# Turning both adjacency matrices on VectorE, with earlier loads and a joint layer in two halves

## The chip, the cores and the metric

One core of a Trainium2 chip runs the whole program. TensorE (PE) does the matrix products, its weight loads are listed as PEld; VectorE (DVE), ScalarE (ACT) and GpSimd (POOL) do the elementwise work, and SyncE (SP) issues all DMAs. The metric is the device time of one execution in microseconds.

## The reference

Sixteen graphs of 512 nodes with 128 features pass through four graph layers; after each one stands a layer norm of input plus output. Constants, biases and the like are left out here:

```python
def ref(x, adj):                       # x (16, 512, 128), adj (16, 512, 512), symmetric pattern only
    # layer 0: h = (eps*x + adj @ x) @ W1 + b1 (512 wide); rms norm; silu; @ W2 + b2
    x = layernorm(x + L0(x, adj))
    # layer 1: d = (rowsum(adj) + 1e-5)**-0.5;  (d adj d) @ (x @ weight) + bias
    x = layernorm(x + L1(x, adj))
    # layer 2: five groups of at most 25 of the first nodes ("joints"), two graph convolutions,
    #          both with relu, 128 -> 256 -> 128, summed with softmax weights
    x = layernorm(x + L2(x, adj))
    # layer 3: layer norm, A = rsqrt(colsum) adj rsqrt(rowsum);  softplus(xn @ W_self + (I - A) xn @ W_neigh)
    x = layernorm(x + L3(x, adj))
```

The products with `adj` need it with the neighbours on the partitions, that is turned against the way it lies in memory. Layers 1 and 3 need its row sums, layer 3 its column sums too.

## The kernel before

Everything is float32. The 16 graphs are taken as 8 pairs, and each engine runs the same list of 9 passes (t = 0 to 8). Pass t does layer 0 of pair t and layers 1 to 3 of pair t-1; at t = 2 to 7 it also ends the softplus and the last norm of pair t-2 (`softplus_sum`, `softplus_stats`, `result`), and the last pass, t = 8, has no layer 0. The order on every engine is the order of the code, and semaphores alone tie the engines together. A name ending in `_ps` counts what PE has put into PSUM, one ending in `_sb` what another engine has put into SBUF. Slot s (0 or 1) is a graph within its pair, and `q` is t's parity, by which buffers alternate.

The adjacency of a pair gets turned in two ways. **Slot 0** is loaded by `load` in one DMA in its plain layout, and PE transposes it in 16 blocks of 128 x 128 (`transpose_adjacency`, L523, four blocks to a PSUM bank), between the products of layer 1; ACT copies every bank to `adjT` and sums its rows on the way, which gives the column sums (L925). **Slot 1** is loaded twice: by `load_runs` into `adjR`, in 512-byte pieces placed so that transposes of 32 x 32 make a whole turned matrix, which DVE does in one instruction (`turn`, L1080), and by `load_rows` into `adjn[1]` for the row sums; ACT then sums the turned matrix (`column_sums`, L933). `adjn` and `adjR` exist once per slot and once in all, and are filled for the next pair when this pair's joint matrices are done (`ahA_sb`, in `load_and_store`). Slot 1's layouts are filled by four DMAs each, one for every 32 partitions.

On PE a pass goes: layer 1's neighbour products (`neighbours1`, L530), its projection (`project1`, L567), layer 0's neighbour products (`neighbours0`, L550, and `diagonal0`, L558), degrees of the joints (L712), layer 0's hidden layer (`hidden`, L583), with layer 2 between its parts (first product L784, second L817), layer 0's second product (`project0`, L615), and layer 3 (`values_rest`, L648, `neighbours3`, L672, `self3`, L684). In layer 2 the ten small products L784 of both halves of 128 hidden units write bank 5; DVE adds the bias (L1304) and takes the relu (L1308), and L817 waits for `hg_sb`. `values_rest` waits for `r2_sb`, which DVE raises after it has added the fused result of layer 2.

## Time and profile before

| | us |
|---|---|
| median of 3 runs | 483.5 |
| lowest and highest | 482.11, 484.58 |
| the profiled execution | 483.27 |
| its span, first to last instruction | 481.3 |

| engine | busy us | share of the span |
|---|---|---|
| PE | 449.6 | 93% |
| DVE | 384.1 | 80% |
| POOL | 287.8 | 60% |
| ACT | 221.4 | 46% |

A row of a timeline has a start, a length, the engine, the line, what is written from what, and a count; in square brackets stand the idle time before it and who ended it. Matmuls overlap, so that their lengths run a little into the next row: on PE the starts are what to read. Every float32 matmul is listed as two. A row of the waits has who waited for whom, us in total, times, and the longest. Pass t = 4 runs from 212.85 to 267.67 us, counted from the first `neighbours1`; passes 2 to 6 look alike to 0.01 us.

### The profile page before, as it was taken

The numbers are of one execution on the slowest core, as the hardware profiler recorded it, in microseconds if no ns is written. First come the engines' busy times: TensorE is split into PE (matmuls) and PEld (weight loads), VectorE is DVE, ScalarE is ACT, GpSimd is POOL, SyncE is SP. The second block draws the span as 40 slices with busy tenths as digits, with TensorE's granted clock in tenths as the row PEclk, the third lists the DMA queues.
The fourth block names the chain that finished last, engine by engine and source line by source line (L and its number), as shares of the span: only waits on it lengthen the run. The fifth ranks groups of instructions, "written<-read, shape, count | busy, mean of one in ns | idle before, by whom it ended". The sixth has DMA issues, their size and how long they took to land.

```text
span 481.3 us, 8413 instructions
## 1 busy us (share of the span) xinstructions
PE 449.6 (93%) x2898; PEld 359.1 (75%) x2898; DVE 384.1 (80%) x1213; ACT 221.4 (46%) x421; POOL 287.8 (60%) x402
## 2 busy tenths in 40 slices
PE   8688899999999999999999999999999999998890
PEld 5357568977699678987689677987689776995590
DVE  2587857987799798987799788987799878966766
ACT  3245467335753558326753358325754248403011
POOL 1144856555874769645894668646894559645522
PEclk9899999999999999999999999999999999999987
DMA  8969200920069001930059001950049001000012
GB/s 189 191 171 227 52 1 9 245 55 1 28 157 167 0 2 44 230 79 1 11 153 187 1 0 46 202 107 0 3 131 211 10 0 45 1 1 1 0 33 56
DMA packets 50799, 36.67 MB, mean 76 GB/s; under 512 B 5705, under 2 KB 42822, under 8 KB 50758
## 3 DMA queue, kind: packets, MB, share of 16 engines
q1 hardware_dynamic: 50758, 36.15, 35.6%
q8 instruction: 23, 0.38, 0.4%
q14 instruction: 18, 0.15, 0.1%
HBM read 31.94 MB, written 4.19 MB: 75 GB/s over the span
## 4 chain that ended last, share of the span: by engine, by line
PE 72%; DVE 17%; issue 4%; DMA 2%; POOL 1%; SPq 1%; ACT 0%; POOLq 0%; DVEq 0%; ACTq 0%
PE bank L672 12%; PE bank L530 10%; PE bank L583 10%; PE bank L550 9%; PE bank L615 5%; PE bank L817 4%; PE bank L592 3%; DVE hT L1201 3%; PE bank L567 3%; PE bank L684 3%; PE bank L648 3%; PE bank L558 3%; DVE x L1206 3%; PE bank L523 2%; DMA adjR<-adj 2%
## 5 line engine op out<-in xcount | busy, mean ns | idle before, releaser
L615 PE MATMUL bank<-w,hT 128*128 128x128 f32 x512 | 65.0, 278 | 3.8 <-ACT hT L1007 3.8
L583 PE MATMUL bank<-aggT,w 128*128 128x512 f32 x128 | 61.8, 606 | 3.9 <-DVE hT L1224 3.2
L615 PEld LDWEIGHTS bank<-w,hT 128*128 128x128 f32 x512 | 61.3, 194 | 4.4 <-ACT hT L1007 4.4
L530 PE MATMUL bank<-adjT,x1s 128*128 128x512 f32 (+2 forms) x144 | 61.3, 547 | 3.1 <-DVE x1s L1415 3.1
L672 PE MATMUL bank<-vs,adjT 128*128 128x128 f32 x512 | 61.6, 276 | 0.0
L1007 ACT ACTIVATE hT<-hT,rmsc 128x512 f32<-128x512 f32 x64 | 42.6, 713 | 36.9 <-DVE hT L1201 36.9
L672 PEld LDWEIGHTS bank<-vs,adjT 128*128 128x128 f32 x512 | 59.6, 193 | 0.0
L1668 POOL TENSOR_TENSOR x1b<-x,bl 128x512 f32<-128x512 f32 x16 | 27.9, 1742 | 36.3 <-DVE x L1410 36.3
L960 ACT ACTIVATE hT<-bank,b1c 128x512 f32<-128x512 f32 x56 | 40.6, 724 | 14.9 <-PE bank L583 14.9
L550 PE MATMUL bank<-adjT,xin 128*128 128x384 f32 (+2 forms) x192 | 47.4, 392 | 0.0
L1201 DVE TENSOR_TENSOR hT<-hT,bank 128x512 f32<-128x512 f32 x64 | 41.1, 672 | 0.7 <-PE bank L602 0.7
L962 ACT ACTIVATE sqT<-bank,b1c 128x512 f32<-128x512 f32 x56 | 40.8, 729 | 0.0
L583 PEld LDWEIGHTS bank<-aggT,w 128*128 128x128 f32 x128 | 21.3, 190 | 21.7 <-issue 9.1
L1482 POOL TENSOR_TENSOR scal<-pw,half 128x8 f32<-128x8 f32 (+1 forms) x16 | 36.5, 2278 | 1.3
L1482 POOL TENSOR_TENSOR rs<-mv,half 128x4 f32<-128x4 f32 x32 | 35.3, 1102 | 2.5
L550 PEld LDWEIGHTS bank<-adjT,xin 128*128 128x128 f32 x192 | 30.7, 196 | 7.1 <-issue 1.3
L530 PEld LDWEIGHTS bank<-adjT,x1s 128*128 128x128 f32 x144 | 23.5, 191 | 16.1 <-issue 11.0
L948 ACT ACTIVATE vs<-pre 128x512 f32<-128x512 f32 x16 | 10.0, 629 | 53.9 <-DVE pre L1454 53.9
L1109 DVE SCALAR_TENSOR_TENSOR r<-bank,scal,x1b 128x128 f32<-128x128 f32 x64 | 18.2, 345 | 19.4 <-PE bank L567 18.8
L1546 POOL TENSOR_TENSOR adjD<-adjT,epsI 128x512 f32<-128x512 f32 x16 | 20.1, 1276 | 16.0 <-ACT adjT L925 8.6
L942 ACT ACTIVATE aggT<-bank 128x512 f32<-128x512 f32 x16 | 9.6, 597 | 41.5 <-PE bank L558 41.5
L1088 DVE TENSOR_REDUCE sums<-adjn_both 128x2 f32<-128x1024 f32 (+1 forms) x17 | 21.3, 1260 | 7.9 <-DMA adjn_both<-adj 7.9
(154 smaller groups left out, 1000.1 us busy)
## 6 DMA issues: line engine op xcount, KB each, us to landing
adjR<-adj SPq DMA_DIRECT2D x32, 256.0 KB, 8.4
adjn_both<-adj SPq DMA_DIRECT2D x32, 256.0 KB, 7.7
adjn_both<-adj SPq DMA_DIRECT2D x7, 1024.0 KB, 5.8
xin<-x SPq DMA_DIRECT2D x8, 256.0 KB, 6.6
xin<-x SPq DMA_DIRECT2D x32, 64.0 KB, 6.1
out<-yout SPq DMA_DIRECT2D x8, 256.0 KB, 2.3
out<-yout SPq DMA_DIRECT2D x32, 64.0 KB, 1.8
adjn_both<-adj SPq DMA_DIRECT2D x2, 512.0 KB, 4.9
```

Of the source, the lines that this page charges most:

```text
L530: last = mm(bank[3 + s][:, lo * P:hi * P], x1s[r][s][:, j, :], adjT[r][s][:, j, lo * P:hi * P], start=(j == 0), stop=(j == NB - 1))
L550: mm(b[:, lo:hi], xin[q][s][:, j, :], adjT[q][s][:, j, lo:hi], start=(j == 0), stop=False)
L583: mm(hidden_bank(s, k)[:, :], w1[:, k * P:(k + 1) * P], aggT[s][:, :], start=True, stop=True).then_inc(hid_ps, 1)
L615: last = mm(b[:, i * P:(i + 1) * P], hT[s][:, k, i * P:(i + 1) * P], w2[:, k, :], start=(k == 0 and i == 0), stop=(k == HB - 1 and i == NB ...
L672: last = mm(bank[s][:, i * P:(i + 1) * P], adjT[r][s][:, j, i * P:(i + 1) * P], vs[s][:, j, :], start=(j == 1 and i == 0), stop=(j == 0 an ...
L960: A(hT[s][:, k, :], hidden_bank(s, k)[:, :], ACT.Identity, bias=b1c[:, k:k + 1]).then_inc(hid_sb, 1)
L962: A(sqT[s][:, k, :], hidden_bank(s, k)[:, :], ACT.Square, bias=b1c[:, k:k + 1]).then_inc(sq_sb, 1)
L1007: A(hT[s][:, k, :], hT[s][:, k, :], ACT.Silu, scale=rmsc[:, k:k + 1]).then_inc(silu_sb, 1)
L1088: V.tensor_reduce(sums[q][:, 0, s, lo:hi], adjn[s][:, lo:hi, :], AX.X, ALU.add).then_inc(rowsum_sb, 1)
L1201: V.tensor_tensor(hT[s][:, k, :], hT[s][:, k, :], bank[1][:, :], ALU.mult).then_inc(norm_sb, 1)
L1482: G.tensor_tensor(out_, in_, half[0:in_.shape[0], 0:n], ALU.pow).then_inc(what, 1)
L1668: G.tensor_tensor(x1b[q][s][:, :, :], x1[s][:, :, :], bl1[:, :].rearrange("p (o d) -> p o d", o=1).to_broadcast([P, NB, D]), ALU.add).then ...
```

## The change

- `adjR` exists once per slot. From the second pair on, both slots are loaded as runs and as rows and turned by DVE, one `turn` after the other at the head of its pass; ACT's `column_sums` runs for both. PE transposes only the first pair, both slots of it, and for this pair the second graph is loaded in the plain layout in one DMA.
- SP no longer waits for the joint matrices. The runs and `x` of the next pair are issued once both turns are done, the rows once row sums and degrees are. Outputs of both slots are stored by four DMAs each from the second pair on.
- DVE's row sums of slot 1 (two halves, L1088) move from beside `turn` and `l1_residual` to just before the joint degrees and before `add_squares(0)`; `zero_sums` moves behind `add_squares(1)`.
- Layer 2's first product writes bank 5 for one half and bank 6 for the other and raises `hg_ps` after each; DVE's bias and relu run per half (`joint_layer`), the first half before `result` of slot 1, the second behind it.
- `values_rest` no longer waits for `r2_sb`.
- `x1` now lies in `r0`. In the first pass the order of PE, DVE and ACT is written anew: transposes of slot 1 before slot 0's diagonal, degrees and joint matrices earlier, DVE's squares of slot 0 after the joint degrees.

```diff
@@ -127,7 +127,7 @@
...
         adjn = [adjn_both[:, s, :, :] for s in range(2)]
-        adjR = sb("adjR", [P, RUNS, P])
+        adjR = two("adjR", [P, RUNS, P])
...
@@ -149,7 +149,7 @@
...
-        x1 = two("x1", [P, NB, D])
+        x1 = r0
...
@@ -440,44 +436,47 @@
...
+                sp.dma_start(adjn[1][:, :, :], graph(adj, 1)).then_inc(adj_in[0][1], 16)
                 sp.dma_start(w1[:, :], l0_w1).then_inc(w1_in, 16)
                 sp.dma_start(b1c[:, :], l0_b1.rearrange("(k p) -> p k", p=P)).then_inc(w1_in, 16)
-                load_runs(0, 1)
-                load_x1(0, 1)
+                sp.dma_start(xin[0][1][:, :, :], graph(x, 1)).then_inc(x_in[0][1], 16)
                 sp.dma_start(con[:, P:], consts[:, P:]).then_inc(con_in, 16)
-                load_rows(0, 1)
                 for dst, src in l0_loads:
                     sp.dma_start(dst, src).then_inc(l0_in, 16)
...
+                if pair == 0:
+                    sp.dma_start(graph(out, g), yout[s][:, :, :]).then_inc(y_out[s], 16)
+                    return
+                for a in range(QB):
+                    sp.dma_start(rows(out, g, a), yout[s][part(a), :, :]).then_inc(y_out[s], 16)
+
+            for t in range(PAIRS):
+                n, q = t + 1, (t + 1) % 2
+                if n < PAIRS:
+                    if t:
+                        sp.wait_ge(turn_sb, 2 * t)
+                    for s in range(2):
+                        load_runs(q, s, 2 * n + s)
+                    for s in range(2):
+                        load_x(q, s, 2 * n + s)
+                    sp.wait_ge(deg_ps, t + 1)
+                    sp.wait_ge(rowsum_sb, 3 * t + 3)
+                    for s in range(2):
+                        load_rows(q, s, 2 * n + s)
+                if t >= 2 and n < PAIRS:
+                    for s in range(2):
+                        store(2 * t - 4 + s, t - 2, s)
+            for s in range(2):
+                store(2 * (PAIRS - 3) + s, PAIRS - 3, s)
             for pair in (PAIRS - 2, PAIRS - 1):
                 for s in range(2):
                     store(2 * pair + s, pair, s)
-            sp.wait_ge(y_out[0], 16 * PAIRS)
-            sp.wait_ge(y_out[1], 16 * QB * PAIRS)
+            for s in range(2):
+                sp.wait_ge(y_out[s], 16 + 16 * QB * (PAIRS - 1))
...
@@ -505,22 +504,18 @@
...
+                def transpose_adjacency(s, j):
...
+                    if s == 0 and j == NB // 2:
+                        pe.wait_ge(adj_in[0][0], 16)
+                    if s == 1 and j == 0:
+                        pe.wait_ge(adj_in[0][1], 16)
+                    if s or j >= 2:
+                        pe.wait_ge(adjT_sb, 4 * s + j - 1)
                     for i in range(NB):
-                        last = tp(bank[j % 2][:, i * P:(i + 1) * P], adjn[0][:, i, j * P:(j + 1) * P], ident)
+                        last = tp(bank[j % 2][:, i * P:(i + 1) * P], adjn[s][:, i, j * P:(j + 1) * P], ident)
                     last.then_inc(tr_ps, 1)
...
@@ -642,8 +639,6 @@
                         pe.wait_ge(xnT_rest_sb, c(s))
                         if not one:
                             pe.wait_ge(r1_sb, c(s))
-                        elif s == 0:
-                            pe.wait_ge(r2_sb, c(1))
                         for i in range(1, NB):
                             last = mm(values_bank(one, s)[:, i * P:(i + 1) * P], xnT[s][:, i * P:(i + 1) * P],
                                       wneigh[:, :], start=True, stop=True)
...
@@ -716,22 +713,24 @@
                 if first:
                     for j in range(NB):
-                        transpose_adjacency(j)
+                        transpose_adjacency(0, j)
                         if j == 1:
                             keep_busy(1, NODES // 2)
                     for j in range(NB):
                         neighbours0(0, j)
+                    for j in range(NB):
+                        transpose_adjacency(1, j)
                     diagonal0(0)
+                    pe.wait_ge(adjT_sb, 2 * NB)
+                    neighbours0(1, 0)
                     for k in range(HB):
                         hidden(0, k)
-                    for j in range(NB):
+                    degrees()
+                    for j in range(1, NB):
                         neighbours0(1, j)
                     diagonal0(1)
-                    degrees()
                     sum_squares(0)
...
                 for j in range(NB):
-                    if one and not first and early + j < NB:
-                        transpose_adjacency(early + j)
                     if one and two_:
                         neighbours1(1, j)
...
@@ -780,11 +779,11 @@
                         sum_squares(0)
                     if two_:
                         for g in range(NG):
-                            at = (k * NG + g) * 2 * JOINTS
-                            last = mm(bank[5][:, at:at + 2 * JOINTS], gw1[:, g, k * P:(k + 1) * P],
+                            at = g * 2 * JOINTS
+                            last = mm(bank[5 + k][:, at:at + 2 * JOINTS], gw1[:, g, k * P:(k + 1) * P],
                                       ygT[:, :, g, :], start=True, stop=True)
-                if two_:
-                    last.then_inc(hg_ps, 1)
+                        last.then_inc(hg_ps, 1)
...
@@ -966,23 +961,22 @@
...
                 if one and two_:
                     neighbours1(0)
-                if one:
-                    adjacency(range(early, NB))
-                if one and two_:
                     neighbours1(1)
...
                 if t == 0:
+                    adjacency(1)
                     neighbours0(0)
                     hidden(0)
                     neighbours0(1)
                 elif one:
-                    column_sums()
+                    column_sums(0)
                     neighbours0(0)
+                    column_sums(1)
                     if t == 1:
...
@@ -1074,30 +1067,31 @@
...
+                def turn(s):
+
+                    dve.wait_ge(run_in[q][s], 16 * QB * (h + q))
+                    V.transpose(adjT[q][s][:, :, :].rearrange("p k (b a c) -> p a b k c", b=NB, a=QB),
+                                adjR[s][:, :, :].rearrange("p (a b) (k c) -> p a b k c", b=NB, c=Q)).then_inc(turn_sb, 1)
...
                 if t == 0:
                     row_sums(0)
-                    turn()
+                    row_sums(1, 0, 2)
+                    row_sums(1, 2, NB)
                 elif one:
-                    turn()
-                    row_sums(1, 0, 2)
+                    turn(0)
+                    turn(1)
...
@@ -1134,7 +1128,6 @@
                 if one and two_:
                     l1_residual(0)
-                    row_sums(1, 2, NB)
                     l1_residual(1)
                     l1_stats()
...
@@ -1247,18 +1236,19 @@
...
+                if one and t:
+                    row_sums(1, 0, 2)
                 if one:
                     joint_degrees()
                 if t == 0:
-                    for k in range(HB):
-                        hidden_rows(1, k)
-                elif one:
                     zero_sums()
...
@@ -1277,6 +1267,8 @@
                 if three and one:
                     softplus_sum(t - 2, 1)
                     softplus_stats(t - 2, 1)
+                if t == 0:
+                    add_squares(0)
...
@@ -1289,23 +1281,31 @@
                             in1=const("block", GI).rearrange("p (g j) -> p g j", g=NG), op0=ALU.mult, op1=ALU.mult)
                     last.then_inc(bd_sb, 1)
                     if t:
+                        row_sums(1, 2, NB)
                         add_squares(0)
                 if three and one:
                     result(t - 2, 0)
-                if one and t:
+                if one:
                     mean_square(0)
+                if t == 0:
+                    for k in range(HB):
+                        hidden_rows(1, k)
+                def joint_layer(k):
+
+                    dve.wait_ge(hg_ps, 2 * u + k + 1)
+                    h1 = hg[:, k, :, :]
+                    V.tensor_tensor(h1, bank[5 + k][:, 0:2 * GI].rearrange("p (g i) -> p g i", g=NG),
+                                    gb1[:, k, :].rearrange("p (g o) -> p g o", o=1).to_broadcast([P, NG, 2 * JOINTS]),
+                                    ALU.add).then_inc(hgb_sb, 1)
+                    dve.wait_ge(hgb_sb, 2 * u + k + 1)
+                    V.tensor_scalar(h1, h1, 0.0, None, ALU.max).then_inc(hg_sb, 1)
+
+                if two_:
+                    joint_layer(0)
                 if three and one:
                     result(t - 2, 1)
                 if two_:
-
-                    dve.wait_ge(hg_ps, u + 1)
-                    n = HB2 * NG
-                    hflat = hg[:, :, :, :].rearrange("p k g i -> p (k g) i")
-                    V.tensor_tensor(hflat, bank[5][:, 0:n * 2 * JOINTS].rearrange("p (n i) -> p n i", n=n),
-                                    gb1[:, :, :].rearrange("p k (g o) -> p (k g) o", o=1).to_broadcast([P, n, 2 * JOINTS]),
-                                    ALU.add).then_inc(hgb_sb, 1)
-                    dve.wait_ge(hgb_sb, u + 1)
-                    V.tensor_scalar(hflat, hflat, 0.0, None, ALU.max).then_inc(hg_sb, 1)
+                    joint_layer(1)
```

PE at the head of pass t = 4, in the code before; L530 is `neighbours1` of slot 0, then of slot 1, L523 the transposes of slot 0, L567 `project1`.

```order
L530 MATMUL bank<-adjT,x1s 128x512 x4
L523 MATMUL bank<-con,adjn_both 128x128 x4
L530 MATMUL bank<-adjT,x1s 128x512
L523 MATMUL bank<-con,adjn_both 128x128 x4
L530 MATMUL bank<-adjT,x1s 128x512
L523 MATMUL bank<-con,adjn_both 128x128 x4
L530 MATMUL bank<-adjT,x1s 128x512
L523 MATMUL bank<-con,adjn_both 128x128 x4
L530 MATMUL bank<-adjT,x1s 128x512
L567 MATMUL bank<-wl,yT 128x128 x4
```

The same place in the changed code, where L525 is `neighbours1`, L564 `project1` and L547 `neighbours0`.

```order
L525 MATMUL bank<-adjT,x1s 128x512 x8
L564 MATMUL bank<-wl,yT 128x128 x4
L547 MATMUL bank<-adjT,xin 128x384
L547 MATMUL bank<-adjT,xin 128x128
L547 MATMUL bank<-adjT,xin 128x256
L564 MATMUL bank<-wl,yT 128x128 x4
```

The sixteen transposes are gone, and nothing else moves there.

DVE at the head of the same pass, before; L1080 is `turn`, L1088 half of slot 1's row sums, L1109 `l1_residual` of one slot, which waits for L567.

```order
L1454 TENSOR_TENSOR pre<-bank,xh 128x512
L1080 STREAM_TRANSPOSE adjT<-adjR 128x4x4x4x32
L1088 TENSOR_REDUCE sums<-adjn_both 128x2
L1109 SCALAR_TENSOR_TENSOR r_0<-bank,scal,x1b 128x128 x4
L1088 TENSOR_REDUCE sums<-adjn_both 128x2
L1109 SCALAR_TENSOR_TENSOR r_1<-bank,scal,x1b 128x128 x4
```

And in the changed code.

```order
L1450 TENSOR_TENSOR pre<-bank,xh 128x512
L1073 STREAM_TRANSPOSE adjT<-adjR 128x4x4x4x32 x2
L1103 SCALAR_TENSOR_TENSOR r_0<-bank,scal,x1b 128x128 x4
L1103 SCALAR_TENSOR_TENSOR r_1<-bank,scal,x1b 128x128 x4
L1112 BN_STATS st_0<-r_0 128x6 x4
```

A second turn comes in, and both row sums have left for later places.

DVE around layer 2's first product in the same pass, before; L1190 and L1195 are `add_squares(0)`, L1169 `result`, L1180 `mean_square(0)`.

```order
L1284 SCALAR_TENSOR_TENSOR bd<-bank,dinv,con 125x125 x2
L1190 TENSOR_TENSOR sqT<-sqT 128x512
L1195 TENSOR_TENSOR sqT<-sqT 128x512
L1169 TENSOR_SCALAR yout<-pre,mv_0,rs_0 128x128 x4
L1180 TENSOR_SCALAR ssq<-bank 128x4
L1169 TENSOR_SCALAR yout<-pre,mv_1,rs_1 128x128 x4
L1304 TENSOR_TENSOR hg<-bank,gb 128x500
```

And in the changed code, where L1297 and L1301 are the bias and relu of one half.

```order
L1276 SCALAR_TENSOR_TENSOR bd<-bank,dinv,con 125x125 x2
L1081 TENSOR_REDUCE sums<-adjn_both 128x2
L1183 TENSOR_TENSOR sqT<-sqT 128x512
L1188 TENSOR_TENSOR sqT<-sqT 128x512
L1162 TENSOR_SCALAR yout<-pre,mv_0,rs_0 128x128 x4
L1173 TENSOR_SCALAR ssq<-bank 128x4
L1297 TENSOR_TENSOR hg<-bank,gb 128x250
L1301 TENSOR_SCALAR hg<-hg 128x250
L1162 TENSOR_SCALAR yout<-pre,mv_1,rs_1 128x128 x4
L1297 TENSOR_TENSOR hg<-bank,gb 128x250
L1301 TENSOR_SCALAR hg<-hg 128x250
```

Half the row sums now stand ahead of the squares, and the first half of the layer ahead of slot 1's result.

## Rows read from the trace of the kernel before

**Rows 1.** The page: busy us, share of the span and instructions of each engine.

```profile
PE 449.6 (93%) x2898; PEld 359.1 (75%) x2898; DVE 384.1 (80%) x1213; ACT 221.4 (46%) x421; POOL 287.8 (60%) x402
```

**Rows 2.** Busy time by stretch: pass 4; start:end and length, engines, granted clock, DMA.

```profile
core 0: us, PE busy (x) PEld busy (x) DVE busy (x) ACT busy (x) POOL busy (x), PEclk, DMA share, GB/s
...
212.85:267.67 54.82, 54.06 (x359) 43.63 (x359) 46.89 (x150) 28.07 (x53) 36.65 (x49) 1.00 0.36 78
```

**Rows 3.** Waits of the whole run: who for whom, us, times, longest.

```profile
PE bank L648 <- DVE r L1395: 3.2, 7, 0.5
...
PE bank L817 <- DVE hg L1308: 2.1, 8, 0.3
```

**Rows 4.** Timeline of PE at the head of pass 4.

```profile
212.68 3.60 PE L530 MATMUL bank<-adjT,x1s 128*128 128x512 f32 x8
216.12 0.60 PE L523 MATMUL bank<-con,adjn_both 128*128 128x128 f32 x4
216.56 1.02 PE L530 MATMUL bank<-adjT,x1s 128*128 128x512 f32 x2
...
221.31 1.05 PE L567 MATMUL bank<-wl,yT 128*128 128x128 f32 x8
```

**Rows 5.** Timeline of DVE in pass 4, from the turn to the relu.

```profile
216.54 2.30 DVE L1080 STREAM_TRANSPOSE adjT<-adjR 128x2048 f32<-128x2048 f32 x1
...
222.40 1.13 DVE L1109 SCALAR_TENSOR_TENSOR r<-bank,scal,x1b 128x128 f32<-128x128 f32 x4 [2.46 <-PE bank L567]
...
230.78 0.19 DVE L1241 CUSTOM_DVE_ANT_0 degj<-bank,con 125x25 f32<-125x25 f32 x1 [0.88 <-PE bank L713]
...
236.74 0.69 DVE L1190 TENSOR_TENSOR sqT<-sqT 128x512 f32<-128x512 f32 x1 [1.47 <-ACT sqT L962]
...
241.22 0.99 DVE L1308 TENSOR_SCALAR hg<-hg 128x500 f32<-128x500 f32 x1
```

**Rows 6.** POOL beside that relu; the relu in the last pass; lengths of `result`.

```profile
240.67 1.26 POOL L1592 TENSOR_TENSOR sqT<-sqT 128x512 f32<-128x512 f32 x1
...
447.84 0.42 DVE L1308 TENSOR_SCALAR hg<-hg 128x500 f32<-128x500 f32 x1
...
L1169 DVE TENSOR_SCALAR yout<-pre,mv,rs x64: 317/342/348, 128.4 to 477.4; 128x128 f32<-128x128 f32 x64
```

**Rows 7.** Timelines of PE and ACT where layer 3's values start.

```profile
254.71 1.58 PE L648 MATMUL bank<-wneigh,xnT 128*128 128x128 f32 x12 [0.45 <-DVE r L1395]
...
254.29 0.67 ACT L1021 ACTIVATE xnT<-bank,betac,gammac 128x384 f32<-128x384 f32 x1 [1.36 <-PE bank L629]
```

**Rows 8.** Timelines of PE and DVE in passes 0 and 1.

```profile
19.45 1.39 PE L583 MATMUL bank<-aggT,w 128*128 128x512 f32 x2 [3.17 <-DVE hT L1224]
...
47.33 3.60 PE L530 MATMUL bank<-adjT,x1s 128*128 128x512 f32 x8
...
56.90 1.05 PE L567 MATMUL bank<-wl,yT 128*128 128x128 f32 x8
...
48.59 2.25 DVE L1093 TENSOR_REDUCE sums<-adjn_both 128x4 f32<-128x2048 f32 x1
```

**Rows 9.** SP's DMA issues in pass 0, its timeline.

```profile
4.38 5.05 SPq L415 DMA_DIRECT2D adjR<-adj  x4
9.48 2.42 SPq L419 DMA_DIRECT2D xin<-x  x4
...
12.41 1.85 SPq L423 DMA_DIRECT2D adjn_both<-adj  x4
...
32.84 0.43 SPq L452 DMA_DIRECT2D betac<-L_gnn_beta  x1
...
34.37 5.61 SPq L415 DMA_DIRECT2D adjR<-adj  x4
...
42.88 1.85 SPq L423 DMA_DIRECT2D adjn_both<-adj  x4
```

**Rows 10.** SP's last issues.

```profile
476.24 0.39 SPq L462 DMA_DIRECT2D out<-yout  x1
477.76 1.77 SPq L465 DMA_DIRECT2D out<-yout  x4
```

151 lines of the change are left out of this document (54 added, 97 removed).

## The prediction

> **What bounds the kernel now.** I read the page's busy times first: TensorE is busy for 449.6 of the span, VectorE for 384.1 [rows 1]. A mean does not say what a pass waits for, so next comes the table by stretch: one pass from t = 2 on lasts 54.82 us, PE is busy for 54.06 of them and DVE for 46.89 [rows 2]. PE is idle for 0.76 us, DVE for 7.93. So a pass is as long as PE's list, and a DVE instruction costs time only where PE stands behind it. The waits of PE name two such places in a pass: 0.45 us (3.2 in seven passes) before layer 3's values, which wait for DVE's fused result, and about 0.27 (2.1 in eight) before layer 2's second product, which waits for DVE's relu [rows 3]. All else that shortens a pass has to come off PE's list.
>
> **The transposes leave PE.** At the head of pass 4 PE alternates between layer 1's products and four groups of transposes. A group starts at 216.12 and the next product at 216.56 [rows 4], so it takes 0.44 us, and four take 1.76. From 212.85 to the projection at 221.31 nothing idles there, so the projection moves up by the whole 1.76 if its input does; ACT has the same copy to make and no transposed banks to empty in between. This holds in passes 2 to 7: 6 x 1.76 = 10.56 us. Pass 1 is counted with the start, below.
>
> **What stands behind it on DVE.** The second turn costs DVE 2.30 us [rows 5]. Row sums only move. DVE now starts its two turns at 216.54 and ends them at 221.1. It then wants the first projection, which PE has at about 220.6 (221.31 less 1.76, plus 1.05 for its length): DVE is late by 0.5 us where it waited for 2.46 before [rows 5]. The second projection ends 2.3 us after the first, so DVE waits for it again and is with PE from there. PE's layer 0 products need turn 0 at 220.6 (there since 218.8) and turn 1 at 225.1 (there since 221.1). Half the row sums, 1.2 us, now fall between `l1_residual` and the joint degrees; the two halves stood ahead of this before, so the degrees start at about 229.4 instead of 230.78, when PE has them at 229.2. The other half goes ahead of the squares, where DVE waited for 1.47 us on ACT [rows 5]; ACT's squares come 1.7 us earlier with PE, and the row sums fill most of that wait. The four waits in this stretch (2.46, 0.88, 1.47 and some tenths) are about 5 us, and what is asked of them is 2.30 for the turn and 1.76 for the earlier PE, 4.06 in all. It is covered, with under 1 us to spare. Over a pass DVE would be busy for some 49.4 of 52.6 us. ACT changes four copies from PSUM for four sums over SBUF of the same length, and is busy for only 28.07 of 54.82 [rows 2].
>
> Here a page speaks against the change. The Trainium skill (VectorE: DVE Perf Modes, Rules for kernel authors) says to transpose 128 x 128 on TensorE where the result may go to PSUM. In engine time the trace agrees: 1.76 us for one graph on PE against 2.30 on DVE. By the page the kernel would stay as it is, near 483; by the rows the dearer engine is the one with 7.93 us free in a pass. What the rule would cost here is the last rival but one.
>
> **Layer 2 in halves.** Before, bias and relu of all 500 columns start after slot 1's result and end at 242.2; the relu alone takes 0.99 us where POOL's addition runs from 240.67 to 241.93, and 0.42 in the last pass, where POOL adds nothing then [rows 5, 6]. Now half is done before slot 1's result, and behind it stand about 0.4 for a bias and 0.3 for a relu of 250 columns. Following the lists with this trace's lengths, slot 1's result ends at 239.5 and the second half at 240.4, when PE, 1.76 earlier, wants it at 240.2. So the small wait of 0.27 stays about as it is. I take 0 for the edit, with ends at +0.27 a pass (the wait goes) and -1.0 (the second rival).
>
> **Values no longer wait.** PE would start them at 254.26 instead of 254.71 [rows 7]. The three products of slot 1 need ACT's copy, which ends at 254.96 (254.29 plus 0.67) [rows 7]; slot 0's take some 0.7, so slot 1 starts at about 255.0 instead of 255.4. I take 0.42 of the 0.45, seven times: 2.94 us. What is late next is DVE's scaling of these values, and PE has 1.8 us of other products ahead of its use, so this holds. Later in the pass DVE waits for PE twice, by about half a us, so DVE follows.
>
> **Loads.** In the steady passes SP issues four runs in 5.61 us at the slowest [rows 9], so the eight runs take 11, eight loads of `x` 5, eight of rows 4 or 5. They start once both turns are done (221) and the last is issued before 242. DVE wants the first rows at about 259, by the lengths of its list. Rows can't start before the row sums end (235), which is later than the runs and `x` take anyway. Stores queue behind the rows, and the result they carry is ready at 239.5: at worst they go a few us later, and the buffer is wanted a pass later. Cost 0.
>
> **The start.** Before, PE waits for 3.17 us in pass 0, because DVE sits in the first turn, which ends at 18.7, and only then copies the hidden layer [rows 8]. The turn goes. PE gets 16 more transposes, some 2.5 us at ACT's pace, that begin when the second graph is in. SP needs 5.05 + 2.42 + 1.85 us less of issuing and two short loads more, so the weights are issued by about 24.5 instead of 32.84 [rows 9], and the next pair's loads begin 8 us earlier. Following each engine's list with the lengths of this trace, joint degrees come 3 us earlier, layer 1 of pass 1 starts on PE at 43 instead of 47.33 [rows 8], and DVE reaches the next row sums at about 45 instead of 48.59 [rows 8]. There it needs the rows of pair 1: they stand behind 2 MB of runs and 0.5 MB of `x`. At 5.61 us for 1 MB [rows 9] that is 11.2 and 5.6 of issuing and 1.9 for the rows: issued at 43.2, landed at 44 to 47. I take a wait of 1 us. PE then ends the first projection of pass 1, before at 57.8 (56.90 and 0.9) [rows 8], at about 54.6. That is 3.2 us, the transposes of pass 1 included; 4.5 if nothing waits, 0 if the rows land only at 48.6, where DVE takes them now.
>
> **The end.** Slot 0's last store is now four DMAs of 1.77 us together instead of one of 0.39; begun at 476.24 they end at 478.01, and slot 1's, ready at 477.76, wait for 0.25 [rows 10]. Two more small instructions on DVE in pass 8 add 0.1. So 0.35 is lost.
>
> **The sum.** The profiled execution took 483.27 us, 1.97 beyond its span; the median of the runs is 483.5. Gains are 10.56 + 2.94 + 3.2 - 0.35 = 16.35, so 466.9, and with the 0.2 to the median 467. A steady pass would last 52.64 us (54.82 - 1.76 - 0.42).
>
> **The rivals.**
> - *The start gives nothing.* The rows of pair 1 land at 48.6 or later, because 4.5 MB instead of 3.5 MB go in small pieces and DVE stands before them with turn and projection behind it. For it speaks that SP's issuing is as slow as the data; against it the 8 us of earlier issue. 467 + 3.2 is 470. Chance 0.17.
> - *POOL's addition holds DVE at the result.* POOL's addition of slot 1's squares, 1.26 us, would now lie beside slot 1's `result` rather than beside the relu. The relu, an operation with a constant, is held up beside it: 0.99 against 0.42 [rows 6]. If `result` were held too, the second half would end at 241.3, PE would wait for 1.0 us, and seven passes make 474. Against it: all 64 instructions of `result` took 317 to 348 ns [rows 6], though I saw none of them beside such an addition. Chance 0.10. The Trainium skill (SBUF — State Buffer, Who interferes with whom) has it so: a scalar operation of VectorE that may use both ports and an instruction of GpSimd exclude one another, and the second one blocks for the whole of the first. That the relu waits agrees with this; whether `result` counts among them no row shows.
> - *DVE's waits can't be used.* The four waits stand in a chain, and if only the first serves, it takes up the turn's 2.30 and nothing is left for the 1.76: PE would wait for the relu where it is now, and a pass gains 0.42. 483.5 less 2.94 and 3 is 477.5. Chance 0.05.
> - *Slower.* The same place, DVE between `pre` and the relu, decides from the point at which less than 2.30 us of its 5 us of waits can be filled. If turns ran beside POOL's additions as badly as the relu does (POOL builds `adjD` from 220 to 222.7, under the second turn), each turn could grow by up to 1.26 us; turns, additions and the moved row sums together would then push the relu by 2.30 + 2.52 less the 2.46 of the first wait, some 2.4 us past where it is now. Over seven passes that is 17 us against 6 from the rest: 494. Nothing in the trace shows a turn growing, it took 2.30 each time. Chance 0.03.
> - *The change does less than it says* (a wait kept by another semaphore of the same instruction): the values wait for their own inputs or bank and the 2.94 stay away: 470. This lies within the range. Chance 0.05.
>
> **How the numbers follow.** The forecast, 464 to 469.5 by its bounds, has a chance of 0.60: 467. The first rival and the last one end at 470, so the range goes up to them and to half of the case with POOL's addition (it may hold in part): 463 to 474. That leaves out unusable waits, slower and what is better than 463 (4.5 at the start and 0.27 seven times), together some 0.15. Half a per cent, 2.4 us, is about what a measurement of this kernel can tell from no change. Only the slower case and a mixture of several misses end above 481: faster 0.95, same 0.02, slower 0.03.
>
> **What would show it.** In the profile after: a steady pass of 52.6 us with PE busy for 52.3 and DVE for about 49.4; two turns of 2.30 us in a row and behind them at most one short wait of DVE for the projection; no wait of PE before the values, and not over 0.3 us before layer 2's second product; the next row sums of pass 0 waiting for a DMA by about 1 us; the first projection of pass 1 ended by 54.6. I am wrong if `result` takes over 1 us beside POOL's addition, if the relu becomes PE's largest wait, or if PE idles in the first pass for data.

## The result, and the profile after

| | us |
|---|---|
| before, median of 4 runs (lowest, highest) | 484.04 (482.11, 486.22) |
| after, median of 4 runs (lowest, highest) | 478.33 (477.55, 479.43) |
| ratio after to before, 95% interval | 0.9882, 0.9834 to 0.9931 |
| the profiled execution after, its span | 478.65, 476.6 |

The change makes the kernel 1.2% faster. I had forecast 467 and a range up to 474: the direction is right, the size is not, and the time lies outside the range. 16.35 us of gain were forecast, the spans of the two profiled executions differ by 4.7. I read the profile after in the order of the first part, against the rows shown there.

The table of busy time by stretch shows two passes that differ, pass 2 and pass 5:

```profile
core 0: us, PE busy (x) PEld busy (x) DVE busy (x) ACT busy (x) POOL busy (x), PEclk, DMA share, GB/s
102.28:155.75 53.47, 52.41 (x345) 42.08 (x344) 49.33 (x153) 28.11 (x53) 35.98 (x49) 1.00 0.53 99
264.25:320.72 56.47, 55.19 (x344) 45.18 (x343) 49.43 (x152) 28.11 (x53) 35.98 (x49) 0.94 0.51 94
```

PE's list (52.41) and DVE's (49.33) are as long as forecast (52.3 and 49.4; before, [rows 2]). But pass 2 has 1.06 us without PE where 0.3 were forecast. Pass 5, with the same work, has 2.78 us more of PE. PEclk, the clock that TensorE was granted as a share of its full 2.4 GHz, is 0.94 there and 1.00 in pass 2. Passes 1 to 8 last 59.28, 53.47, 53.45, 55.05, 56.47, 53.46, 53.46 and 48.96 us. So two things went wrong: a steady pass is 0.82 us longer than the 52.64 forecast, and passes 1, 4 and 5 are longer still.

The waits of the whole run, who for whom, us in total, times, longest:

```profile
PE bank L815 <- DVE hg L1301: 6.1, 7, 1.2
PE bank L525 <- DVE x1s L1411: 5.1, 2, 3.6
```

The wait before the values [rows 3] is gone. The one before layer 2's second product has grown from 2.1 to 6.1 us and is PE's largest. The timelines of DVE, POOL and PE at that place in pass 4 say why:

```profile
234.31 0.41 DVE L1297 TENSOR_TENSOR hg<-bank,gb 128x250 f32<-128x250 f32 x1
234.75 0.29 DVE L1301 TENSOR_SCALAR hg<-hg 128x250 f32<-128x250 f32 x1
234.96 2.09 DVE L1162 TENSOR_SCALAR yout<-pre,mv,rs 128x128 f32<-128x128 f32 x4
236.97 0.40 DVE L1297 TENSOR_TENSOR hg<-bank,gb 128x250 f32<-128x250 f32 x1
237.41 0.29 DVE L1301 TENSOR_SCALAR hg<-hg 128x250 f32<-128x250 f32 x1
...
235.45 1.26 POOL L1588 TENSOR_TENSOR sqT<-sqT 128x512 f32<-128x512 f32 x1
...
237.76 2.61 PE L815 MATMUL bank<-hg,gw 128*128 128x50 f32 x20 [0.93 <-DVE hg L1301]
```

The first half's bias and relu (from 234.31) now stand ahead of slot 1's `result`, which starts at 234.96, and POOL's addition of the squares begins half a microsecond after it. `result` takes 2.09 us for its four instructions, slot 0's a little earlier took 1.11; the longest `result` instruction of the run lasts 1329 ns, about as long as POOL's addition. Before, it was the relu that stood there, at 0.99 [rows 5, 6]. The second half follows `result`, and PE waits for it.

What differs between the passes is seen on PE behind this wait. Here is the same stretch of pass 5:

```profile
293.06 3.24 PE L815 MATMUL bank<-hg,gw 128*128 128x50 f32 x20 [1.19 <-DVE hg L1301]
296.09 1.18 PE L801 MATMUL bank<-ahatT,con 125*128 125x125 f32 x4
297.07 0.63 PE L826 MATMUL bank<-con,vgT 128*125 128x128 f32 x2
297.50 1.91 PE L612 MATMUL bank<-w,hT 128*128 128x128 f32 x8
```

In pass 2, at a granted clock of 1.00, L801's four take 0.67 us and L612's eight 1.06. Here they take 1.18 and 1.91, about 1.8 times as much, and the granted clock from 296.09 to 302.00 is 0.56: nearly all of this stretch runs at the lower level, 1.2 GHz. Pass 1 has it too, behind a wait of 3.59 us for slot 1's `x1s`:

```profile
43.00 3.70 PE L525 MATMUL bank<-adjT,x1s 128*128 128x512 f32 x8
50.29 6.30 PE L525 MATMUL bank<-adjT,x1s 128*128 128x512 f32 x8 [3.59 <-DVE x1s L1411]
```

The same eight products take 3.70 and 6.30 us. The row by stretch has a granted clock of 0.62 there:

```profile
50.30:57.30 7.00, 7.00 (x16) 3.42 (x16) 4.82 (x5) 0.67 (x2) 6.84 (x8) 0.62 0.22 55
```

**The theory**, in two steps: first, POOL's addition and an operation with scalars on DVE (`result`, the relu) exclude one another, so DVE is late with `hg` by 0.98 us; and second, behind the wait that this puts on PE, or the one in pass 1, the granted clock falls. **The rivals**: the halves cost nothing and `result` is slow for another reason; the slow products are slow by their data or the memory, or by chance; the saving of the values or of the transposes was never there. Below, a "fall" is a stretch behind a wait in which the granted clock drops to the lower level for some microseconds.

### The profile page after: what moved, and what is told of

The parts are those of the page before. It is cut to its first block, busy times and chain, and to the rows that moved or that the text cites. A ratio compares the mean times of both kernels' runs of the same rounds, so it can differ in the third digit from the quotient of the medians.

```text
span 476.6 us, 8328 instructions
## 1 busy us (share of the span) xinstructions
PE 442.2 (93%) x2802; PEld 351.1 (74%) x2802; DVE 398.7 (84%) x1235; ACT 221.5 (46%) x421; POOL 284.7 (60%) x402
## 4 chain that ended last, share of the span: by engine, by line
PE 76%; DVE 9%; SPq 7%; issue 2%; POOL 2%; DMA 2%; ACT 1%; POOLq 0%; DVEq 0%
PE bank L667 11%; PE bank L612 11%; PE bank L525 11%; PE bank L580 9%; PE bank L547 8%; PE bank L815 4%; PE bank L564 3%; PE bank L679 3%; PE bank L589 3%; DVE yout L1162 3%; PE bank L555 3%; SPq L447 2%; DMA adjn_both<-adj 2%; PE bank L783 2%; PE bank L643 1%
## 5 line engine op out<-in xcount | busy, mean ns | idle before, releaser
L612 PE MATMUL bank<-w,hT 128*128 128x128 f32 x512 | 66.2, 281 | 2.4 <-ACT hT L1001 2.4
L612 PEld LDWEIGHTS bank<-w,hT 128*128 128x128 f32 x512 | 62.4, 197 | 3.2 <-ACT hT L1001 3.2
L525 PE MATMUL bank<-adjT,x1s 128*128 128x512 f32 (+2 forms) x144 | 59.9, 567 | 5.1 <-DVE x1s L1411 5.1
L525 PEld LDWEIGHTS bank<-adjT,x1s 128*128 128x128 f32 x144 | 26.4, 197 | 32.4 <-issue 24.6
L1664 POOL TENSOR_TENSOR x1b<-r,bl 128x512 f32<-128x512 f32 x16 | 27.9, 1742 | 34.7 <-DVE r L1406 34.7
L547 PE MATMUL bank<-adjT,xin 128*128 128x384 f32 (+2 forms) x192 | 46.3, 384 | 0.0
L928 ACT ACTIVATE sqT<-adjT 128x512 f32<-128x512 f32 x56 | 34.4, 618 | 0.0
L547 PEld LDWEIGHTS bank<-adjT,xin 128*128 128x128 f32 x192 | 29.6, 191 | 5.7
L1478 POOL TENSOR_TENSOR rms<-ssq,half 128x4 f32<-128x4 f32 x16 | 16.9, 1059 | 27.2 <-DVE ssq L1173 27.2
L1073 DVE STREAM_TRANSPOSE adjT<-adjR 128x2048 f32<-128x2048 f32 x14 | 31.5, 2286 | 0.0
```

Source lines behind the costliest of these rows:

```text
L525: last = mm(bank[3 + s][:, lo * P:hi * P], x1s[r][s][:, j, :], adjT[r][s][:, j, lo * P:hi * P], start=(j == 0), stop=(j == NB - 1))
L547: mm(b[:, lo:hi], xin[q][s][:, j, :], adjT[q][s][:, j, lo:hi], start=(j == 0), stop=False)
L612: last = mm(b[:, i * P:(i + 1) * P], hT[s][:, k, i * P:(i + 1) * P], w2[:, k, :], start=(k == 0 and i == 0), stop=(k == HB - 1 and i == NB ...
L928: A(sqT[s][:, j, :], adjT[q][s][:, j, :], ACT.Identity, accum_out=sums[q][:, 1, s, j:j + 1]).then_inc(colsum_sb, 1)
L1073: V.transpose(adjT[q][s][:, :, :].rearrange("p k (b a c) -> p a b k c", b=NB, a=QB), adjR[s][:, :, :].rearrange("p (a b) (k c) -> p a b k ...
L1478: G.tensor_tensor(out_, in_, half[0:in_.shape[0], 0:n], ALU.pow).then_inc(what, 1)
```

## The experiments

All times are medians; the kernel before ran beside them on the same chip. Each variant starts from the changed kernel unless said otherwise, and the edits keep the computation, except that matmuls on a tile that nobody reads are added in three.

### The changed kernel again

> The changed kernel once more, as the measure for the three beside it. Both theories: 478.3 us as before (477.6 to 479.4); passes 2, 3, 6 and 7 of 53.46 us each, passes 4 and 5 of 55.05 and 56.47 if the falls of TensorE's granted clock stand at the same places in every execution; if they come by chance, they move to other passes or their number changes.

478.36 us. The execution that was profiled is the slowest of the four, 482.26 us. In it passes 2 to 7 last 54.74, 54.74, 55.03, 56.53, 55.00 and 54.89 us, with the clock at 0.97, 0.97, 0.97 and 0.94 in the first four, and pass 1 lasts 55.82. In pass 1 PE waited for 2.72 us instead of 3.59, and the eight products behind it took 3.70 us, not 6.30, so that the first projection ended at 55.4 and not at 57.3:

```profile
50.88 3.70 PE L525 MATMUL bank<-adjT,x1s 128*128 128x512 f32 x8 [2.72 <-DVE x1s L1411]
```

So the falls don't belong to fixed passes. They come with some waits and not with others, in different passes of each execution.

### POOL's addition behind the relu

```diff
                 if one and t:
+                    pool.wait_ge(hg_sb, 2 * u + 2)
+                    add_squares(1)
                     pool.wait_ge(sq_sb, 8 * t + 8)
```

(and taken out where it stood, ahead of `l2_scale`, for t > 0)

> POOL's addition of slot 1's squares stands behind POOL's l2_scale and waits for the second half's relu, so it can't lie beside slot 1's result. My theory (the addition holds result, PE then waits 0.93 us, and the granted clock falls behind that wait in two passes): result takes 1.11 us again for its four instructions, PE's wait before layer 2's second product is at most 0.2 us, a pass lasts 52.6 to 52.7, seven passes give 0.85 each = 5.9, and the falls in passes 4 and 5 (1.6 and 3.0 us) go with the wait: 467.8. Rival A (the falls have nothing to do with that wait): only the 5.9, 472.4, with two passes still over 54. Rival B (the addition is not what holds result): 478.3 and result still 2.1 us.

467.84 us, ratio 0.9678 (0.9645 to 0.9711). DVE and PE in pass 4:

```profile
231.90 1.11 DVE L1162 TENSOR_SCALAR yout<-pre,mv,rs 128x128 f32<-128x128 f32 x4
232.92 0.41 DVE L1297 TENSOR_TENSOR hg<-bank,gb 128x250 f32<-128x250 f32 x1
233.37 0.29 DVE L1301 TENSOR_SCALAR hg<-hg 128x250 f32<-128x250 f32 x1
...
233.71 2.43 PE L815 MATMUL bank<-hg,gw 128*128 128x50 f32 x20
```

`result` takes 1.11 again, PE doesn't wait, and passes 2 to 7 last 52.64, 52.63, 52.95, 52.70, 52.63 and 52.64 at a granted clock of 1.00; the forecast's steady pass was 52.64. Nothing of the DVE or PE work was touched, only when POOL adds. The kernel is 10.5 us faster than the changed one. Falls are left outside these passes: the eight products of pass 1 take 5.40 us behind a wait of 3.67, and the last pass takes 49.94 instead of 48.96.

### The halves undone

```diff
-                if two_:
-                    joint_layer(0)
                 if three and one:
                     result(t - 2, 1)
                 if two_:
-                    joint_layer(1)
+                    dve.wait_ge(hg_ps, u + 1)      # bias and relu of all 500 columns, as before
```

(with one bank and one `hg_ps` a pass, as before)

> The joint layer in one piece again, as before the change; all else as changed. My theory: the first half's bias and relu (0.65 us) are what pushed slot 1's result under POOL's addition, which starts 0.5 us after result does. Without them result begins 0.65 us earlier and ends as the addition begins; bias and relu of 500 columns follow, the relu held to about 1.0 us; PE's wait is about 0.3 us instead of 0.93, a pass 52.85, and the clock falls go: 483.5 - ... worked out from the changed kernel, 478.3 - 7 x 0.6 - 4.6 = 469.5, faster than with the halves. Rival (the halves neither cost nor gain, as I forecast): 478.3. Rival (the halves help, the wait would be longer without them): 480 or more.

469.67 us, ratio 0.9713 (0.9684 to 0.9743). DVE and POOL in pass 4:

```profile
232.02 1.12 DVE L1162 TENSOR_SCALAR yout<-pre,mv,rs 128x128 f32<-128x128 f32 x4
233.05 0.68 DVE L1300 TENSOR_TENSOR hg<-bank,gb 128x500 f32<-128x500 f32 x1
233.76 0.98 DVE L1304 TENSOR_SCALAR hg<-hg 128x500 f32<-128x500 f32 x1
...
233.21 1.26 POOL L1584 TENSOR_TENSOR sqT<-sqT 128x512 f32<-128x512 f32 x1
```

`result` is done before POOL begins, the relu takes the hit (0.98), and PE waits for 0.27: a pass of 52.80, with the clock at 1.00 in passes 2 to 7. The edit that I had valued at nothing costs 8.7 us in this place. The bias, with one input in PSUM and beside the same addition, takes 0.68 us, as it does in the kernel before with POOL's addition moved away (0.67).

### The second half ahead of slot 1's result

```diff
                 if two_:
                     joint_layer(0)
+                    joint_layer(1)
                 if three and one:
                     result(t - 2, 1)
-                if two_:
-                    joint_layer(1)
```

> The changed kernel with POOL's addition where it was, but DVE does the second half of the joint layer ahead of slot 1's result instead of behind it. The collision with POOL stays and DVE is held as long; only what PE waits for comes before it. By the trace of the changed kernel the second half's data are there at about 235.2 of pass 4, bias 0.4 us and relu 0.3: done at 236.0, or at 236.8 if the relu itself is held until POOL's addition (from 235.45) ends; PE wants it at 236.8. My theory (what costs is that PE's input stands behind the held instructions): PE's wait at most 0.1 us, a pass 52.65, the clock does not fall there: 468. Rival (whatever stands beside the addition makes PE wait as before, since the relu is held longer than I think): a wait of 0.5 us or more, 473 to 476.

474.68 us, ratio 0.9805 (0.9771 to 0.9838). My expectation of 468 failed, and its rival (473 to 476) holds. The wait at L815 is gone, as I said, but another has its place:

```profile
PE bank L826 <- DVE vgT L1334: 4.3, 6, 0.7
```

`result` (1.10 us) now stands between the relu and DVE's copy of layer 2's second product, and PE waits for that copy by 0.71 us in each of six passes; passes last 53.32 to 53.62 and three of them 54.6 to 54.7. Here the relu of the second half is held (1.12 us for 0.29):

```profile
233.32 1.12 DVE L1301 TENSOR_SCALAR hg<-hg 128x250 f32<-128x250 f32 x1
...
233.03 1.26 POOL L1587 TENSOR_TENSOR sqT<-sqT 128x512 f32<-128x512 f32 x1
```

DVE is behind PE by the held time, wherever in this stretch it is held; only the name of the wait changes.

### PE's wait filled with matmuls

```diff
+                if one and two_:
+                    pe.wait_ge(sq_sb, 8 * t + 6)
+                    keep_busy(1)
                 if two_:
                     pe.wait_ge(hg_sb, 2 * u + 2)
```

> The changed kernel, with POOL's addition where it was, so that result is still held; but TensorE does one matmul of 512 columns on data that nobody reads (0.88 us, by the fill in pass 1 of the run before) in the 0.93 us in which it waited before layer 2's second product. The work, its order and the time at which the relu is ready are the same. Clock theory (the granted clock falls because PE stood idle here): a pass stays at 53.46 in all of passes 2 to 7, none of 54.7 to 56.5; the changed kernel's own profiled executions had 4.6 and 5.3 us over 53.46 in passes 2 to 7, so 478.3 - 4.6 to 5.3 = 473 to 474. Rival (the falls come from the small matmuls of 50 columns there, or by chance): passes of 54.7 to 56.5 stay, 478.3.

473.01 us, ratio 0.9784 (0.9733 to 0.9836). The collision stays, `hg` comes as late, and the passes last 53.47, 53.46, 53.75, 53.72, 53.47 and 53.46 us at a granted clock of 1.00. Pass 5, which had 56.47 at a clock of 0.94:

```profile
260.60:314.32 53.72, 53.26 (x346) 42.35 (x345) 49.42 (x153) 28.11 (x53) 35.98 (x49) 1.00 0.52 99
```

The falls of passes 2 to 7 are gone and with them 5.3 us of the median, by useless work in an idle stretch. This parts the two steps of the theory: about 5.3 us are the clock, the other 5.2 down to 467.84 are the wait itself (six passes at 0.82 are 4.9). The split is rough, since the falls differ from execution to execution: against this run's profile, passes 2 to 7 of the two profiles of the changed kernel are 4.0 and 9.6 us longer. The executions that were only timed say the same as the profiled ones. The granted clock, as a mean over the whole execution, lies between 0.984 and 0.991 in all four here, between 0.985 and 0.988 in the four with POOL's addition moved, and between 0.964 and 0.978 in all eight of the changed kernel.

### The same wait without a collision

```diff
                 if two_:
+                    if one:
+                        pe.wait_ge(norm_sb, 8 * t + 1)
                     pe.wait_ge(hg_sb, 2 * u + 2)
```

on the kernel with POOL's addition behind the relu.

> POOL's addition behind the relu (467.84 by itself), and PE waits before layer 2's second product for DVE's first normalised block too, which is ready about 1.05 us later than PE wants to start. Nothing of the data is late and no engine is held: only TensorE is idle, by 0.9 to 1.05 us, at the place where the changed kernel is idle for 0.93. Clock theory (such a wait at this place makes the granted clock fall in some passes): 7 x 1.0 = 7.0 for the wait and a fall of 1.3 to 3.0 us in two to four passes, 4 to 6 us in all: 479 to 481. Rival (the falls came from the collision of POOL and DVE or from something else): 474.8 and all passes at 53.6 to 53.7.

481.59 us, ratio 0.9935 (0.9897 to 0.9973); single runs lie from 477.73 to 483.5, and their mean granted clock from 0.964 to 0.977.

```profile
PE bank L817 <- DVE hT L1196: 7.4, 7, 1.3
...
101.15:157.39 56.24, 55.09 (x344) 45.16 (x343) 48.23 (x152) 28.11 (x53) 35.99 (x49) 0.94 0.50 94
157.39:210.98 53.59, 52.40 (x345) 42.08 (x343) 48.34 (x153) 28.11 (x53) 36.00 (x49) 1.00 0.53 99
```

A line is added to 467.84 that does nothing but wait about 1 us, and 13.8 us come on top: some 7 for seven waits, the rest from passes such as the first of these rows. In the profiled execution two passes (56.24 and 56.51) fell, four (53.58 to 53.88) did not. The falls need no collision, only an idle PE. Why one wait of 1.06 us has a fall behind it and the next of the same length has none stays open.

### Pass 1 filled

```diff
+                if t == 1:
+                    pe.wait_ge(r0_sb, 1)
+                    keep_busy(7)
                 for j in range(NB):
                     if one and two_:
                         neighbours1(1, j)
```

> Seven matmuls of 512 columns on data that nobody reads (0.46 us each, 3.2 us) fill PE's wait of 3.59 us in pass 1 before the second slot's layer 1 products. Theory of the clock (the granted clock falls because PE was idle, and the 8 products then take 6.30 instead of 3.60 us): they take 3.7 us, the stretch 50.3 to 57.3 has a granted clock of 1.0 instead of 0.62, the first projection of pass 1 ends at about 54.7 instead of 57.3, and the kernel takes 478.3 - 2.6 = 475.7. Rival (they are slow because their data comes late or the turns on DVE take the memory's ports): 478.3 and 6.3 us as before.

479.43 us (476.82 to 480.95): no gain, by a mistake of mine. Seven such matmuls are 14 instructions and take 6.17 us, not 3.2. They delay the products by 2.3 us, which then take 3.60 us instead of 6.30. The products are fast again, as the theory of the clock says; the fill cost what it gave. PE's wait of 0.93 us before layer 2's second product is still there, and four of passes 2 to 7 fell (54.93 to 56.12 us). With four, and with POOL's addition behind the relu:

> POOL's addition behind the relu (467.84 by itself), and four such matmuls (14 instructions took 6.17 us for seven, so 3.5 us for four) in PE's wait of 3.67 us in pass 1; the seven of the run before were 2.4 us too long, and the gain went into that. Clock theory: the eight products behind it take 3.6 to 3.7 us instead of 5.40, the first projection of pass 1 ends 1.7 us earlier: 466.1. Rival (they were slow for another reason): 467.8.

467.15 us, ratio 0.9668 (0.9625 to 0.971). Products of 3.60 us again and the first projection at 52.70 instead of 55.04, but the profiled execution had a fall early in its last pass, behind a wait of 1.54 us (50.60 us; 48.96 in the changed kernel, without a fall), and the difference to 467.84 is within what the runs scatter. Whether the fill pays is left open.

### The row sums of pair 1 later, and the values' wait back

```diff
-                if t < PAIRS - 1:
+                if t and t < PAIRS - 1:
                     next_row_sums()
...
+                if t == 0:
+                    next_row_sums()        # behind both l0_norm
```

> POOL's addition behind the relu (467.84 by itself), and the row sums of pair 1 (2.29 us on DVE and 1.02 of waiting for the DMA) behind slot 1's x1s in pass 0 instead of ahead of it. Slot 1's x1s then waits only for POOL's rs0: PE's wait in front of slot 1's layer 1 products falls from 3.67 to about 1.8 us, their clock falls less (4 us or under for the eight instead of 5.40), the first projection ends at about 52.7 instead of 56.1; DVE is then late with the two turns by 2 us, of which its waits take up about 1. My theory: 467.8 - 2.5 = 465.3. Rival (the row sums are needed as early, DVE is the bound in pass 1 and nothing is gained): 467.8. Other rival: the turns move out and PE waits for turn 1: 469.

466.15 us, ratio 0.965 (0.9606 to 0.9694); the runs (465.82 to 468.39) overlap with those of the version without this edit (466.58 to 468.89), so the 1.7 us are not clear of noise. PE's wait is 2.7 us, not 1.8, since slot 1's scaling runs into another of POOL's additions:

```profile
47.65 2.05 DVE L1406 TENSOR_SCALAR r<-r,mv,rs 128x128 f32<-128x128 f32 x4 [1.41 <-POOL rs L1480]
...
47.58 1.26 POOL L1666 TENSOR_TENSOR x1b<-r,bl 128x512 f32<-128x512 f32 x1
```

For the values, the old wait again:

```diff
                             pe.wait_ge(r1_sb, c(s))
+                        elif s == 0:
+                            pe.wait_ge(r2_sb, c(1))
```

> POOL's addition behind the relu (467.84 by itself), and the values wait for the fused joints again, as before the change. By the trace of the changed kernel the removal was worth 0.33 us in a pass (2.36 to 2.03 between the products around it), not the 0.42 I took: a pass 52.97, 467.8 + 7 x 0.33 = 470.1. Rival (what it gives is given back later, at the ACT copy of slot 1 or at DVE's scaling): 467.8 to 468.5. Rival (with a wait of PE back at this place, the granted clock falls in some passes too): over 471.

470.53 us, ratio 0.9728 (0.9683 to 0.9774); passes of 52.99 instead of 52.64. The removal is worth 0.35 a pass, 2.5 in all; the medians differ by 2.7, so nothing of it is given back later.

### The kernel before, with POOL's addition behind its relu

```diff
                 if one and t:
+                    pool.wait_ge(hg_sb, u + 1)
+                    add_squares(1)
```

> The kernel before the change with the same move of POOL's addition behind the relu. Theory of the exclusion: the relu of 500 columns takes 0.42 us instead of 0.99, PE's wait of 0.27 goes, a pass 54.55, 7 x 0.27 = 1.9: 481.6. So the move is worth 2 us there and 10.5 here, and nearly all of the gain of the moved version is the change's own. Rival (the move is a gain of its own that any version would have): 473.

480.06 us, ratio 0.9929 (0.99 to 0.9957), 3.3 us less than the kernel before beside it (483.37). Its relu of 500 columns takes 0.42 us instead of 0.99, a pass 54.63 instead of 54.81. Over six passes that is 1.1 of the 3.3 us. In the profiled executions the rest lies elsewhere: layer 1 of pass 1 starts 0.9 earlier, and the last pass, whose work is the same, takes 48.41 instead of 49.35 because it has no fall. Between this and 467.84, the same placing in both, lie 12.2 us: the change's own work.

### The best version

POOL's addition behind the relu, the row sums of pair 1 later, and

```diff
                     l0_scale(1)
+                    if t == 0:
+                        pool.wait_ge(x1_sb, 2)
                     l0_bias(0)
```

> POOL's addition behind the relu, the row sums of pair 1 behind slot 1's x1s (466.15 together), and POOL's l0_bias of pair 0 waits for both slots' x1. In the run with the row sums moved, slot 1's scaling in pass 0 took 2.05 us for its four instructions instead of 1.11, beside POOL's l0_bias of slot 0. Theory of the exclusion: 1.11 again, PE's wait before slot 1's layer 1 products 1.7 us instead of 2.7, the start 0.95 earlier: 465.2. Rival (POOL's biases come too late for l1_residual, or are not what held the scaling): 466.2 or more.

465.03 us (463.31 to 465.39), ratio 0.9604 (0.9574 to 0.9634): 4.0% faster than before and 2.8% than the changed kernel. Its profiled execution has no fall in passes 1 to 8. Slot 1's scaling in pass 0 takes its normal length:

```profile
45.35 1.11 DVE L1406 TENSOR_SCALAR r<-r,mv,rs 128x128 f32<-128x128 f32 x4 [1.40 <-POOL rs L1480]
...
47.25 3.70 PE L525 MATMUL bank<-adjT,x1s 128*128 128x512 f32 x8 [1.78 <-DVE x1s L1411]
```

## Why the prediction was wrong

**The transposes: right.** The timeline of PE at the head of pass 4 has all products in a row, and the projection 6.87 us behind their start, where it was 8.63 before [rows 4]: 1.76 us, as forecast.

```profile
209.20 7.03 PE L525 MATMUL bank<-adjT,x1s 128*128 128x512 f32 x16
216.07 1.05 PE L564 MATMUL bank<-wl,yT 128*128 128x128 f32 x8
```

**What stands behind them on DVE: right.** The two turns take 4.50 us and don't grow; DVE's wait for the first projection is gone and one of 0.92 for the second is left; DVE is busy for 49.3 us.

**Values: right in kind, 0.35 instead of 0.42 a pass.** The twelve products of the values take 1.86 us without the wait and 1.58 with it: slot 1's wait for ACT's copy a little longer than I took.

**Loads and start: the walk was right, its price was not.** SP issues the weights by 25.04 (forecast 24.5), layer 1 of pass 1 starts on PE at 43.00 (43), DVE waits 1.02 us for the rows (1). Two of these agreements are partly luck. The 43 varies: in the profiled executions of the changed kernel and of the variants that leave pass 0 alone it lies between 42.2 and 44.7. And SP issues the eight runs in 5.78 us, not 11.2, and the last of the rows at 39.45, not 43.2, but DVE gets them only at 46.2. The first projection of pass 1 ends at 57.3, however, not 54.6. The part that failed priced the second four products (eight instructions) after a long wait of PE at their normal length. They took 2.6 us more at a granted clock of 0.62; filled or after a shorter wait they take 3.60 to 3.70. In the second execution of the changed kernel, after a wait of 2.72 us, the projection ended at 55.4, near the forecast.

**The end: right, but hidden.** The last pass takes 48.96 us, where before it took 49.35; that looks like a gain. But the pass before holds a fall and the one after doesn't: PE is busy for 33.68 there and for 32.54 here. Without a fall the old code takes 48.41 (the kernel before with POOL's addition moved), so about 0.5 us are lost, where 0.35 were forecast.

**Layer 2 in halves: the step that failed.** I gave it 0, with ends at +0.27 and -1.0 a pass. I worked out that slot 1's `result` would end at 239.5 of pass 4 in the old times, and left POOL's addition, which begins in the middle of it, out of the sum. With it, PE waits for 0.93 to 1.19 us in each of passes 2 to 7, where I had 0.27. In pass 1, which has no `result`, the relu was held (1.14 us), but PE came only as it ended. That was the second rival, at 474 (for seven passes; there are six) with a chance of 0.10, and its own condition, "`result` over 1 us beside POOL's addition", came true: 2.09 us. The rule by which `result` would be held stood beside it (the Trainium skill, SBUF — State Buffer, Who interferes with whom), and the relu's 0.99 had it in [rows 6]. What I set against it, 64 instructions of `result` at 317 to 348 ns, was no evidence, as I had said myself that none of them ran beside such an addition. The relu and `result` are both operations with scalars from SBUF to SBUF, and the one row shown that bore on the question said yes; it should have been the likeliest case.

The trace of the kernel before had more to say than its rows. Slot 1's scaling in pass 0, L1410, is an instruction of the same form as `result`: 128x128, a subtraction and a multiplication, with a scalar of `mv` and one of `rs`. It started before POOL's addition of a bias had ended, and its four took 1.37 us instead of 1.11, one of them 607 ns instead of 341. DVE's `degz`, with 2 columns, took 1.06 us beside another addition in each of passes 2 to 7, and 0.17 in pass 0:

```profile
50.01 1.27 POOL L1668 TENSOR_TENSOR x1b<-x,bl 128x512 f32<-128x512 f32 x1
50.76 1.37 DVE L1410 TENSOR_SCALAR x<-r,mv,rs 128x128 f32<-128x128 f32 x4
...
230.88 1.26 POOL L1501 TENSOR_TENSOR xb<-xin,b 128x512 f32<-128x512 f32 x1
231.11 1.06 DVE L1245 TENSOR_SCALAR degz<-deg 125x2 f32<-125x2 f32 x1
```

A search for lines of one form with uneven lengths would have found both before anything ran.

**What no step had: the clock.** The collision alone, six passes at 0.82, makes 472 of 467. The forecast's span was 464.9 and 476.6 was measured. Of the 11.7 us, 4.9 are the collision, 1.3 and 2.75 the clock in passes 4 and 5 (against the run with the wait filled), and 2.6 the clock in pass 1. The rows of before show waits of PE of at most 0.5 us in a steady pass and a clock of 1.00 [rows 2, 3], and the text of the prediction took every wait of PE at its own length. The last pass of before had the warning. Behind waits of 0.91 and 0.66 us the twelve products of the values take 2.77 us there, 1.86 in the last pass of the changed kernel, and the granted clock is 0.83:

```profile
454.73 0.55 PE L629 MATMUL bank<-con,xh 128*128 128x128 f32 x3 [0.91 <-DVE xh L1210]
...
456.75 0.62 PE L629 MATMUL bank<-con,xh 128*128 128x128 f32 x3 [0.66 <-DVE xh L1210]
457.16 2.77 PE L648 MATMUL bank<-wneigh,xnT 128*128 128x128 f32 x12
...
452.50:462.50 10.00, 8.32 (x48) 6.85 (x48) 7.23 (x27) 1.34 (x2) 4.21 (x10) 0.83 0.00 0
```

With POOL's one instruction moved, the kernel takes 467.84 us against the 467 forecast. That it comes so near, and that its steady pass is 52.64 as forecast, is partly luck. The sum kept a wait of 0.27 before layer 2's second product, which is gone there, and took 0.42 for the values, which gave 0.35. With the halves undone, where the 0.27 stays as in the sum, a pass is 52.80.

## What to carry to other kernels

Before an edit moves work by half a microsecond, lay the other engines' timelines over the new place: an operation with scalars on VectorE that comes to lie beside a GpSimd addition of 1.3 us can be held for all of it, and an edit that "only reorders" is then a cost. Put such an addition where VectorE does something that isn't held, or let it wait for the instruction that must be in time. Price an idle stretch of TensorE above its own length where the engine is otherwise full, and try first whether filling it with useless matmuls changes the clock. To see whether an instruction can be held or slowed, look through the trace for the same form with different lengths, the first and the last pass included.
